# Softmax sums divided out behind the output projection, or on ScalarE, in place of a reciprocal spread by TensorE

## The chip, the cores and the metric

One Trainium2 chip, one core of it. The metric is the device time in microseconds of one execution of the whole program. TensorE (PE) does the matrix products, VectorE (DVE), ScalarE (ACT) and GpSimd (POOL) the element-wise work, SyncE (SP) issues most transfers. Each engine runs its own instructions in order and waits on semaphores.

## The reference, cut to what matters

Eight stages on x of 2 x 256 x 512 with a context of 2 x 512 x 512, each adding tanh(gate) times its result to x. Three of them are the attentions that the change touches:

```
# first (l1x): 32 query heads, 8 key/value heads of 128, q and k rms-normed, keys = context + x (768)
# second (l2x): 32 / 8 heads of 128, rotary q and k, keys = context (512), a mask is added
# third (l3x): 16 / 4 heads of 96, keys = context + x (768)
attn = softmax(q @ k.T * scale)
out  = attn @ v
x    = x + tanh(g) * (out @ Wo)
```

The others are a quantised product, a small LoRA mixture, a sparse row network, a gated LoRA and three routed experts.

## The kernel before, in words

All products that must keep fp32 accuracy are made of bf16 pairs: each operand is split into a high and a low part, and `three` (L31 to L33) issues high x high, one low part at a time. So whatever becomes an operand of TensorE needs a copy to its high part (ScalarE, as a rule) and a subtraction to its low part (VectorE or GpSimd).

One class, `Attention`, writes all three attentions as one software pipeline over slots s. A *unit* u is one query head of a group of four, for 128 of the 256 queries: 128 rows of scores. Four units with the same keys and rows make a *quad* q; eight units (one key/value head of one batch element) make a *half* H; 16 a *round* (one set of weights). The first and the second attention have 128 units, 32 quads; the third 64 units, 16 quads. In slot s each engine runs, in a fixed order written out in `tensor`, `scalar`, `vector`, `gpsimd`: the scores of unit s, the probabilities of unit s or near it, the value product of the quad that began 12 slots ago, its output product some 7 slots later, and a piece of the projections (q, k, v) of a half to come. Semaphores carry everything between engines; `self.wait(engine, semaphore, n)` waits for a count.

What a unit passes through: scores into PSUM (TensorE; 2 score buffers, 3 in the second attention), maximum (VectorE, `dve_max`; in the second attention it also adds the mask, writes the scores into a buffer E, and a second instruction negates the maximum), exponential with its sum (ScalarE, `act_exp`, L677, into one of three buffers E), high part (`act_prob`, L685), low part (GpSimd, `pool_prob`, L926), a 32x32 block transpose (VectorE, `dve_blocks`, L873), and per quad 16 transfers that finish the transposition (SyncE, `sp_quad`, L1021).

What a quad passes through, and the change is about:

- `dve_recip` (L865) takes the reciprocals of the four sums, `pe_recip` (L545) spreads them: four fp32 transposes of a broadcast column into PSUM bank 4, so that they lie in the layout of the output. `act_recip` (L690) copies that to SBUF.
- `pe_values` (L533 to L535) makes (probabilities x values) transposed, in the same bank 4.
- `dve_output` (L882) multiplies the two, `act_output_high` (L697) and `pool_output_low` (L931) split the result.
- `pe_output` makes the product with Wo, all four heads accumulated in bank 5, which the key turns (`pe_turn`) use too in the first and third attention.
- `dve_add` (L887) adds gate x bank 5 to x, once per quad.

The projections are made in pieces of six or twelve products, some in each slot (`job_pieces`), in banks 6 and 7 by turns; ScalarE takes the high parts (`act_block`), VectorE the low parts (`dve_block`), and a bank is free behind the latter (`job_dve`). Per round the weights are split: three parts of q, k, v and two of Wo. In the first attention the key rows are also rescaled: squares (ScalarE), sums (VectorE), factors (GpSimd, L951), rescaling (ScalarE, `act_key_rows`, L649), transposes (TensorE, L500).

## Time and profile before

| | |
|---|---|
| median of 3 runs | 1761.68 us (1759.55 to 1762.87) |
| the profiled execution | 1760.03 us, span of the profile 1758.2 us |
| mean granted TensorE clock | 0.965 of full speed |
| TensorE, weight load, VectorE, ScalarE, GpSimd busy | 90%, 55%, 63%, 59%, 63% of the span |
| first attention | 98.8 to 716.3 us |
| second attention | 836.5 to 1334.9 us |
| third attention | 1371.6 to 1662.4 us |

Times in the profile are microseconds from the start of the span, "mean ns" that of one instruction. L12 is line 12 of the kernel. A row of the timeline is start, length, engine, line, operation, what it writes and reads, how many were merged and, in brackets, how long the engine was idle before it and what ended that. Consecutive TensorE products overlap in the records, so the distance of their starts is what one costs. The engine name with a q (SPq) is the queue that issues transfers. Some TensorE records are missing.

### The profile page before, as it was taken

To read this page: it belongs to the slowest core of one execution; us is meant where nothing else is said; L and a number is where in the kernel's file an instruction comes from. 1 tells how busy PE (TensorE), PEld (TensorE's weight loads), DVE (VectorE), ACT (ScalarE), POOL (GpSimd) and SP (SyncE) were. 2 spreads that over 40 slices of the span, in tenths; PEclk is the share of its full clock that TensorE was granted. 3 is DMA by queue.
4 is the path that set the end of the run, shared out by engine and by line. 5 is a ranking of instruction groups with operands and counts; after the bars stand their busy time and mean duration, and the time that the engine had idled before them with its cause. 6 is when DMAs were issued, how large, how long until landed. Compare 5 with 4: busy or idle time off the path is not lost. (4 is left out here: it accounts for less than half of the span.)

```text
span 1758.2 us, 27806 instructions
## 1 busy us (share of the span) xinstructions
PE 1579.7 (90%) x9749; PEld 966.7 (55%) x9880; DVE 1101.3 (63%) x2061; ACT 1039.0 (59%) x1874; POOL 1103.3 (63%) x782
## 2 busy tenths in 40 slices
PE   2788999999999999699789999999986899999778
PEld 0365666666666654344545555555533777675433
DVE  7446666666666666582577777777753576566464
ACT  1338878787787876331366666566651287667361
POOL 6527768677686777433477876687651276747461
PEclk9898999999999999899999999999998899999988
DMA  3214555464553546410245543554342156556520
GB/s 120 114 61 100 118 114 150 82 157 106 122 148 80 119 105 140 167 42 1 102 109 134 136 124 87 134 135 96 78 115 70 46 129 141 110 103 128 119 120 24
DMA packets 245610, 188.32 MB, mean 107 GB/s; under 512 B 23728, under 2 KB 237104, under 8 KB 238304
## 3 DMA queue, kind: packets, MB, share of 16 engines
q1 hardware_dynamic: 241104, 148.27, 36.2%
q10 hardware_dynamic: 4368, 38.28, 5.9%
q8 instruction: 79, 1.29, 0.3%
q14 instruction: 59, 0.48, 0.1%
HBM read 76.35 MB, written 1.05 MB: 44 GB/s over the span
## 5 line engine op out<-in xcount | busy, mean ns | idle before, releaser
L926 POOL TENSOR_TENSOR l1x_probs<-l1x_exp,l1x_probs 128x768 bf16<-128x768 f32 x128 | 233.0, 1828 | 89.6 <-ACT l1x_probs L685 89.5
L926 POOL TENSOR_TENSOR l2x_probs<-l2x_exp,l2x_probs 128x512 bf16<-128x512 f32 x128 | 163.5, 1281 | 69.8 <-ACT l2x_probs L685 69.7
L677 ACT ACTIVATE l1x_exp<-psum,l1x_exp_bias,l1x_q_scale 128x768 f32<-128x768 f32 x128 | 126.6, 989 | 113.2 <-DVE l1x_exp_bias L856 112.8
L31 PE MATMUL psum<-round_weights_hi,context_T_hi 128*128 128x256 bf16 (+1 forms) x640 | 173.8, 272 | 9.7 <-PEq L1467 6.1
L677 ACT ACTIVATE l2x_exp<-l2x_exp,l2x_exp_bias 128x512 f32<-128x512 f32 x128 | 92.3, 721 | 152.7 <-DVE l2x_exp_bias L850 152.0
L854 DVE TENSOR_REDUCE l1x_score_max<-psum 128x1 f32<-128x768 f32 x128 | 121.9, 952 | 92.6 <-PE psum L33 92.6
L32 PE MATMUL psum<-round_weights_lo,context_T_hi 128*128 128x256 bf16 (+1 forms) x640 | 173.8, 272 | 0.0
L33 PE MATMUL psum<-round_weights_hi,context_T_lo 128*128 128x256 bf16 (+1 forms) x640 | 173.7, 271 | 0.0
L936 POOL TENSOR_TENSOR round_weights_lo<-round_weights,round_weights_hi 128x1024 bf16<-128x1024 f32 (+1 forms) x60 | 124.1, 2072 | 67.1 <-ACT round_weights_hi L710 67.0
L926 POOL TENSOR_TENSOR l3x_probs<-l3x_exp,l3x_probs 128x768 bf16<-128x768 f32 x64 | 116.4, 1823 | 48.5 <-ACT l3x_probs L685 48.4
L873 DVE STREAM_TRANSPOSE l1x_prob_blocks<-l1x_probs 128x768 f32<-128x768 f32 x128 | 124.2, 970 | 28.4 <-POOL l1x_probs L926 28.2
L685 ACT ACTIVATE l1x_probs<-l1x_exp 128x768 bf16<-128x768 f32 x128 | 137.1, 1071 | 1.0
L846 DVE CUSTOM_DVE_ANT_0 l2x_exp<-psum,l2x_mask 128x512 f32<-128x512 f32 x128 | 87.5, 683 | 54.1 <-PE psum L33 51.5
L873 DVE STREAM_TRANSPOSE l2x_prob_blocks<-l2x_probs 128x512 f32<-128x512 f32 x128 | 90.1, 705 | 30.2 <-POOL l2x_probs L926 24.7
L32 PE MATMUL psum<-round_weights_lo,x_normed_T_hi 128*128 128x256 bf16 (+2 forms) x320 | 100.1, 313 | 7.2 <-DVE x_normed_T_lo L165 6.8
L31 PE MATMUL psum<-x_normed_T_hi,round_weights_hi 128*128 128x256 bf16 (+1 forms) x384 | 105.2, 274 | 1.5 <-DVE l3x_v_lo L782 0.8
L33 PE MATMUL psum<-x_normed_T_hi,round_weights_lo 128*128 128x256 bf16 (+1 forms) x384 | 105.1, 274 | 0.0
L32 PE MATMUL psum<-x_normed_T_lo,round_weights_hi 128*128 128x256 bf16 (+1 forms) x384 | 105.0, 274 | 0.0
L31 PE MATMUL psum<-round_weights_hi,x_normed_T_hi 128*128 128x256 bf16 (+2 forms) x317 | 98.9, 312 | 6.4 <-issue 3.9
L33 PE MATMUL psum<-round_weights_hi,x_normed_T_lo 128*128 128x256 bf16 (+2 forms) x320 | 100.0, 312 | 0.0
L685 ACT ACTIVATE l2x_probs<-l2x_exp 128x512 bf16<-128x512 f32 x128 | 99.1, 774 | 1.2
L859 DVE TENSOR_REDUCE l3x_exp_bias<-psum 128x1 f32<-128x768 f32 x64 | 61.0, 954 | 61.6 <-PE psum L33 61.3
(379 smaller groups left out, 4748.2 us busy)
## 6 DMA issues: line engine op xcount, KB each, us to landing
l1x_pT<-l1x_prob_blocks SPq DMA_DIRECT2D x512, 96.0 KB, 2.3
l2x_pT<-l2x_prob_blocks SPq DMA_DIRECT2D x512, 64.0 KB, 2.0
l3x_pT<-l3x_prob_blocks SPq DMA_DIRECT2D x256, 96.0 KB, 2.3
round_weights<-l_qkv_dram ACTq DMA_DIRECT2D x12, 1536.0 KB, 6.1
l1x_wo_raw<-l_wo_dram ACTq DMA_DIRECT2D x7, 1024.0 KB, 8.3
l2x_wo_raw<-l_wo_dram ACTq DMA_DIRECT2D x7, 1024.0 KB, 8.4
round_weights<-l_qkv_dram SPq DMA_DIRECT2D x4, 1536.0 KB, 11.8
l3f_w_raw<-l_w_dram SPq DMA_DIRECT2D x6, 1024.0 KB, 13.0
```

What stands on the lines that cost most here:

```text
L31: pe.matmul(out, lh, rh, start=first, stop=False)
L32: pe.matmul(out, lh, rl, start=False, stop=False)
L33: return pe.matmul(out, ll, rh, start=False, stop=last)
L677: act.activation(E[:], E[:] if self.rope else c.ps[:, lo:hi], ACT.Exp, bias=self.bias[:, i:i + 1], scale=scale, accum_out=self.sums[:, i:i ...
L685: act.activation(high, self.E[u % 3][:], ACT.Copy).then_inc(self.p_hi, 1)
L846: dve.tensor_tensor_reduce(out=self.E[u % 3][:], in0=c.ps[:, lo:hi], in1=self.mask[:, H % 2 * 2 + t, :], scale=1.0, scalar=-3.0e38, op0=AL ...
L854: dve.reduce_max(top, c.ps[:, lo:hi], AX.X).then_inc(self.max_done, 1)
L859: dve.reduce_max(bias, c.ps[:, lo:hi], AX.X, negate=True).then_inc(self.bias_done, 1)
L873: dve.transpose(out=self.blocks[q % 2][:, :, u % 4, :], in_=self.probs[u % 3][:].rearrange("p (j b) -> p j b", b=32)).then_inc(self.p_bloc ...
L926: pool.tensor_tensor(low, self.E[u % 3][:], high, ALU.subtract).then_inc(self.p_lo, 1)
L936: pool.tensor_tensor(self.qkv[1][:, :, cols], self.qkv_raw[:, :, cols], self.qkv[0][:, :, cols], ALU.subtract).then_inc(self.qkv_lo, 1)
```

## The change

The spread of the reciprocals (`pe_recip`, `act_recip`) is gone in all three attentions, and with it the scaling of the output. ScalarE now reads the value product from bank 4 for the high part, VectorE (no longer GpSimd) makes the low part.

- First and third attention: the output is left unscaled, Wo's product is made per head (head 0 in bank 4, heads 1 to 3 in bank 5; in the last 7 quads banks 6, 7 and 5 by turns), and VectorE adds each head to x by itself, with gate / sum as its factor (`dve_scale`, `dve_add`). Each product waits for the add that empties its bank, each add for the one before.
- Second attention: ScalarE multiplies the exponentials by their reciprocal (`act_scale`), one unit behind the exponential; high part, low part and block transpose follow one slot later. Wo's heads still accumulate in one bank; the last three quads have one each. The maximum is written negated at once.
- Around it the order moves: how many pieces of projection stand in a slot, where turns, weight splits and rescaled key rows stand, and in the second attention the query weights are split by row chunk.

The diff, cut (left out: declarations of semaphores and buffers, the order of splits in `split_parts` and `act_weights`, moves within `vector` and `gpsimd`):

```diff
-        self.END = self.U + self.PV + 10
-        self.job_pieces = (3, 2, 4, 1, 3, 2, 4, 1) if latents else (3, 3, 2, 0, 3, 3, 2, 0)
-        self.block_slots = (1, 3, 5, 6, 8) if latents else (1, 3, 5, 7)
-        self.turn_slots = (9, 10, 13) if rope else (9, 13)
+        self.END = self.U + self.PV + 9
+        self.job_pieces = (2, 2, 4, 2, 2, 2, 4, 2) if latents else (3, 3, 2, 0, 3, 3, 2, 0)
+        self.block_slots = (2, 3, 5, 6, 8) if latents else (1, 3, 5, 7)
+        self.turn_slots = (9, 11, 13) if rope else (9, 13)
         self.turn_bank = 3 if rope else 5
         self.pv_pieces = (2, 2, 2, 0) if latents else (2, 2, 0, 0)
         self.pv_last = 2 if latents else 1
+        self.heads_of_wo = (7, 7, 8, 8) if rope else (7, 7, 8, 9)
+        self.wo_splits = {0: 0, 1: 1} if rope else {0: 0, 2: 1}
+        self.qkv_splits = {0: 0, 4: 1, 5: 2} if rope else {0: 0, 3: 1, 5: 2}
+        self.SCALED = 0 if rope else self.Q
+        self.OPEN = self.Q - (self.TAIL if rope else self.FREE)
...
+    def scaled(self, u):
+        return u >= 4 * self.SCALED
+    def recips(self, q):
+        return min(q, self.SCALED) + 4 * max(q - self.SCALED, 0)
+    def adds(self, q, h):
+        return GROUP * q + h + 1 if q < self.SCALED else GROUP * self.SCALED + q - self.SCALED + 1
+    def units_at(self, s):
+        return [u for u in (s - 1, s) if 0 <= u < self.U and u + self.scaled(u) == s]
+    def heads_at(self, s):
+        out = []
+        for q in range(self.Q):
+            for h in range(GROUP):
+                if 4 * q + self.PV + self.heads_of_wo[0 if q >= self.Q - self.TAIL else h] == s:
+                    out.append((q, h))
+        return out
+    def open_index(self, q, h):
+        return GROUP * (q - self.OPEN) + h
+    def wo_bank(self, q, h):
+        if self.rope:
+            return q % self.TAIL if q >= self.OPEN else 5
+        if q >= self.OPEN:
+            return (6, 7, 5)[self.open_index(q, h) % 3]
+        return 5 if h else 4
...
-        self.wait(pe, self.max_done if self.rope else self.exp_done, u - self.SLOTS + 1)
+        self.wait(pe, self.bias_done if self.rope else self.exp_done, u - self.SLOTS + 1)
...
-            self.wait(pe, self.recip_saved, q + 1)
+            self.wait(pe, self.o_lo, q)
+            if not self.rope:
+                self.wait(pe, self.x_done, self.adds(min(q - 2, self.OPEN - 1), 0))
...
-    def pe_recip(self, pe, q):
-        self.wait(pe, self.recip_done, q + 1)
-        self.wait(pe, self.o_made, q)
-        for h in range(GROUP):
-            i = (4 * q + h) % self.UNITS
-            last = pe.transpose(self.c.bank(4, P, self.HD, at=h * P),
-                                self.recip[:, i:i + 1].to_broadcast([P, self.HD]), self.c.ident[:])
-        last.then_inc(self.recip_made, 1)
     def pe_output(self, pe, q, h, s):
         c, HD = self.c, self.HD
         if h == 0:
             self.wait(pe, self.o_lo, q + 1)
-            self.wait(pe, self.x_done, q)
-            if not self.rope:
+        if self.rope:
+            if h == 0 and q < self.OPEN:
+                self.wait(pe, self.x_done, q)
+            elif h == 0 and q == self.OPEN:
+                self.wait(pe, self.bias_done, self.U)
+        elif q < self.OPEN:
+            if h == 0:
+                self.wait(pe, self.o_lo, min(q + 2, self.Q))
+                self.wait(pe, self.x_done, self.adds(q - 1, 0))
+            else:
+                self.wait(pe, self.x_done, self.adds(q, h - 1) if h > 1 else self.adds(q - 1, GROUP - 1))
+            if h == 1:
                 self.wait(pe, self.turn_lo, self.turns_by(s))
-            if self.norm:
+            if h == 1 and self.norm:
                 self.wait(pe, self.q_summed, min((s + 2) // 8 + 1, self.H))
+        else:
+            k = self.open_index(q, h)
+            if k == 0:
+                self.wait(pe, self.job_dve, self.NBLK * self.H)
+            self.wait(pe, self.x_done, self.adds(self.OPEN, 0) + k - 3 if k > 2 else self.adds(self.OPEN - 1, GROUP - 1))
+            if k == 2:
+                self.wait(pe, self.turn_lo, self.XN * self.H)
+            if k == 2 and self.norm:
+                self.wait(pe, self.q_summed, self.H)
         if h % 2 == 0:
             self.wait(pe, self.wo_lo, 2 * (q // 4) + h // 2 + 1)
-        last = three(pe, c.bank(5), [o[0:HD, h * P:(h + 1) * P] for o in self.oT[q % 2]],
-                     [w[0:HD, h, :] for w in self.wo], h == 0, h == GROUP - 1)
-        if h == GROUP - 1:
-            last.then_inc(self.wo_made, 1)
+        three(pe, c.bank(self.wo_bank(q, h)), [o[0:HD, h * P:(h + 1) * P] for o in self.oT[q % 2]],
+              [w[0:HD, h, :] for w in self.wo], h == 0 or q < self.SCALED,
+              h == GROUP - 1 or q < self.SCALED)\
+            .then_inc(self.wo_made, 1)
...
-            if s % 4 == 0:
-                for q in self.quad_at(s, self.PV + 8):
-                    self.pe_output(pe, q, 2, s)
-                    self.pe_output(pe, q, 3, s)
-            else:
+            if self.rope and s % 4 == 0:
+                for q, h in self.heads_at(s):
+                    self.pe_output(pe, q, h, s)
+            if s % 4:
                 self.pe_value_pieces(pe, s)
             for k, at in enumerate(self.turn_slots):
                 for H in self.half_at(s, at):
                     self.pe_turn(pe, H, k, s)
-            for p in self.pieces_at(s):
-                if p == first_x:
-                    ln.tensor_turn(pe)
-                    ln.wait_parts(pe)
-                self.pe_piece(pe, p)
+            heads = self.heads_at(s) if not self.rope or s % 4 else []
+            pieces = self.pieces_at(s)
+            ahead = len(pieces) // 2 if s % 4 == 3 and not self.rope else len(pieces)
+            for p in pieces[:ahead]:
+                self.pe_next_piece(pe, p, ln)
             if s % 4 == 0:
                 self.pe_value_pieces(pe, s)
-            for q in self.quad_at(s, self.PV - 1):
-                self.pe_recip(pe, q)
-            for q in self.quad_at(s, self.PV + 7):
-                self.pe_output(pe, q, 0, s)
-                self.pe_output(pe, q, 1, s)
+            for q, h in heads[:1]:
+                self.pe_output(pe, q, h, s)
+            for p in pieces[ahead:]:
+                self.pe_next_piece(pe, p, ln)
+            for q, h in heads[1:]:
+                self.pe_output(pe, q, h, s)
...
+        self.wait(act, *((self.p_scaled, u + 1 - 4 * self.SCALED) if self.scaled(u) else (self.exp_done, u + 1)))
         self.wait(act, self.p_blocks, u - 2)
         high, _ = self.word_parts(self.probs[u % 3][:])
         act.activation(high, self.E[u % 3][:], ACT.Copy).then_inc(self.p_hi, 1)
-    def act_recip(self, act, q):
-        self.wait(act, self.recip_made, q + 1)
-        act.activation(self.recip_sb[0:self.HD, :], self.c.bank(4, BANK, self.HD), ACT.Copy)\
-           .then_inc(self.recip_saved, 1)
+    def act_scale(self, act, u):
+        E, i = self.E[u % 3], u % self.UNITS
+        self.wait(act, self.recip_done, self.SCALED + u + 1 - 4 * self.SCALED)
+        act.activation(E[:], E[:], ACT.Copy, scale=self.recip[:, i:i + 1]).then_inc(self.p_scaled, 1)
     def act_output_high(self, act, q):
-        self.wait(act, self.o_made, q + 1)
-        self.wait(act, self.wo_made, q - 1)
-        act.activation(self.oT[q % 2][0][0:self.HD, :], self.o_sb[0:self.HD, :], ACT.Copy).then_inc(self.o_hi, 1)
-    def piece_cols(self, part):
-        return slice(*((0, self.KW), (self.KW, self.KW + 2 * self.HD), (self.KW + 2 * self.HD, self.W))[part])
+        self.wait(act, self.pv_done, q + 1)
+        self.wait(act, self.wo_made, GROUP * (q - 1))
+        made, (high, _) = self.output_target(q)
+        act.activation(high, made, ACT.Copy).then_inc(self.o_hi, 1)
...
+            if 0 <= s - 1 < self.U and self.scaled(s - 1):
+                self.act_scale(act, s - 1)
+            for q in self.quad_at(s, self.PV + self.pv_last):
+                self.act_output_high(act, q)
             for k, at in enumerate(self.turn_slots):
                 for H in self.half_at(s, at):
                     self.act_turn(act, H, k)
             for j, at in enumerate(self.block_slots[:self.KVB] if self.rope else self.block_slots):
                 for H in self.half_at(s, at):
                     self.act_block(act, H, j)
+            self.act_weights(act, s)
+            for u in self.units_at(s):
+                self.act_prob(act, u)
             if self.norm:
-                for H in self.half_at(s, 8):
+                for H in self.half_at(s, 7):
                     self.act_key_rows(act, H)
-            for q in self.quad_at(s, self.PV - 1):
-                self.act_recip(act, q)
-            self.act_weights(act, s)
-            if 0 <= s < self.U:
-                self.act_prob(act, s)
-            for q in self.quad_at(s, self.PV + self.pv_last):
-                self.act_output_high(act, q)
...
-                                     scale=1.0, scalar=-3.0e38, op0=ALU.add, op1=ALU.max,
-                                     accum_out=top).then_inc(self.max_done, 1)
-            self.wait(dve, self.max_done, u + 1)
-            dve.tensor_scalar(bias, top, -1.0, None, ALU.mult).then_inc(self.bias_done, 1)
+                                     scale=-1.0, scalar=3.0e38, op0=ALU.add, op1=ALU.min,
+                                     accum_out=bias).then_inc(self.bias_done, 1)
...
+    def dve_recip_of(self, dve, u):
+        i = u % self.UNITS
+        self.wait(dve, self.exp_done, u + 1)
+        dve.reciprocal(self.recip[:, i:i + 1], self.sums[:, i:i + 1]).then_inc(self.recip_done, 1)
+    def scale_col(self, q, h):
+        i = (4 * q + h) % (2 * self.UNITS)
+        return self.scale[:, i:i + 1]
+    def dve_scale(self, dve, q):
+        at = 4 * q % (2 * self.UNITS)
+        self.wait(dve, self.recip_done, q + 1)
+        dve.tensor_scalar(self.scale[:, at:at + 4], self.recip[:, 0:4], self.c.gates[:, self.gate:self.gate + 1], None,
+                          ALU.mult).then_inc(self.scale_done, 1)
...
-    def dve_output(self, dve, q):
-        made = self.c.bank(4, BANK, self.HD).rearrange("p (i h b) -> p h i b", i=4, h=GROUP)
-        scale, out = (v[0:self.HD, :].rearrange("p (h i b) -> p h i b", i=4, h=GROUP) for v in (self.recip_sb, self.o_sb))
-        self.wait(dve, self.pv_done, q + 1)
-        self.wait(dve, self.o_lo, q)
-        dve.tensor_tensor(out, made, scale, ALU.mult).then_inc(self.o_made, 1)
-    def dve_add(self, dve, q):
+    def dve_output_low(self, dve, q):
+        made, (high, low) = self.output_target(q)
+        self.wait(dve, self.o_hi, q + 1)
+        dve.tensor_tensor(low, made, high, ALU.subtract).then_inc(self.o_lo, 1)
+    def dve_add(self, dve, q, h):
         c, t = self.c, q % 4
-        self.wait(dve, self.wo_made, q + 1)
-        dve.scalar_tensor_tensor(c.x[:, t, :], c.bank(5), c.gates[:, self.gate:self.gate + 1], c.x[:, t, :],
+        self.wait(dve, self.wo_made, GROUP * q + h + 1)
+        if q >= self.SCALED:
+            scale = c.gates[:, self.gate:self.gate + 1]
+        else:
+            self.wait(dve, self.scale_done, q + 1)
+            if h:
+                self.wait(dve, self.x_done, self.adds(q, h - 1))
+            scale = self.scale_col(q, h)
+        dve.scalar_tensor_tensor(c.x[:, t, :], c.bank(self.wo_bank(q, h)), scale, c.x[:, t, :],
                                  ALU.mult, ALU.add).then_inc(self.x_done, 1)
+    def adds_at(self, s):
+        return [(q, h) for q, h in self.heads_at(s) if h == GROUP - 1 or q < self.SCALED]
...
+            late = self.adds_at(s - 1) if s % 4 != 2 or self.rope else []
+            for q, h in late[1:] if s % 4 == 0 and not self.rope else late:
+                self.dve_add(dve, q, h)
             if 0 <= s < self.U:
                 self.dve_max(dve, s)
-            if 0 <= s - 2 < self.U:
-                self.dve_blocks(dve, s - 2)
-            for q in self.quad_at(s, 5):
-                self.dve_recip(dve, q)
+            if s % 4 == 3 and not self.rope:
+                for q, h in self.adds_at(s)[:1]:
+                    self.dve_add(dve, q, h)
             if self.norm:
                 for H in self.half_at(s, 6):
                     self.dve_key_sums(dve, H)
+            for u in self.units_at(s - 2):
+                self.dve_blocks(dve, u)
+            for q in self.quad_at(s, 5):
+                if q < self.SCALED:
+                    self.dve_recip(dve, q)
+            if 0 <= s - 1 < self.U and self.scaled(s - 1):
+                self.dve_recip_of(dve, s - 1)
+            for q in self.quad_at(s, 6):
+                if q < self.SCALED:
+                    self.dve_scale(dve, q)
             for q in self.quad_at(s, self.PV + self.pv_last):
-                self.dve_output(dve, q)
-            for q in self.quad_at(s, self.PV + 9):
-                self.dve_add(dve, q)
+                self.dve_output_low(dve, q)
+            if s % 4 == 1 and not self.rope:
+                for q, h in self.adds_at(s):
+                    self.dve_add(dve, q, h)
...
-    def pool_output_low(self, pool, q):
-        high, low = (o[0:self.HD, :] for o in self.oT[q % 2])
-        self.wait(pool, self.o_hi, q + 1)
-        pool.tensor_tensor(low, self.o_sb[0:self.HD, :], high, ALU.subtract).then_inc(self.o_lo, 1)
```

## Rows read from the trace of the kernel before

**Rows 1.** The page, part 1: busy time by engine over the span.
```profile
PE 1579.7 (90%) x9749; PEld 966.7 (55%) x9880; DVE 1101.3 (63%) x2061; ACT 1039.0 (59%) x1874; POOL 1103.3 (63%) x782
```

**Rows 2.** Busy time by stretch, the middle of each attention; last: clock, DMA, GB/s.
```profile
178.00:690.00 512.00, 499.59 (x3433) 325.64 (x3488) 332.31 (x552) 402.19 (x714) 382.44 (x244) 1.00 0.52 119
911.00:1306.00 395.00, 384.39 (x2133) 215.62 (x2172) 286.52 (x754) 256.82 (x498) 292.96 (x226) 0.99 0.46 115
1446.00:1635.00 189.00, 185.66 (x1245) 124.90 (x1244) 120.62 (x166) 134.19 (x231) 125.65 (x75) 1.00 0.58 122
```

**Rows 3.** Reciprocals of the three attentions' middles: lengths, first and last start.
```profile
L865 DVE RECIPROCAL l1x_exp_recip<-l1x_exp_sums x24: 133/135/136, 200.8 to 623.3; 128x4 f32<-128x4 f32 x24
...
L865 DVE RECIPROCAL l2x_exp_recip<-l2x_exp_sums x23: 133/135/136, 921.9 to 1236.3; 128x4 f32<-128x4 f32 x23
...
L865 DVE RECIPROCAL l3x_exp_recip<-l3x_exp_sums x9: 134/135/138, 1454.4 to 1589.8; 128x4 f32<-128x4 f32 x9
```

**Rows 4.** TensorE in order of time, four transposes and what follows them.
```profile
943.16 0.60 PE L545 MATMUL psum<-identity,l2x_exp_recip 128*128 128x128 f32 x4
943.60 0.38 PE L31 MATMUL psum<-l2x_wo_hi,l2x_oT_hi 128*128 128x512 bf16 x1
```

**Rows 5.** What TensorE waited for: us in total, times, longest.
```profile
PE psum L500 <- ACT l1x_key_rows L649: 11.6, 5, 4.2
...
PE psum L545 <- DVE x_normed L882: 10.5, 13, 1.6
...
PE psum L31 <- DVE l1x_v_lo L782: 2.7, 8, 0.5
```

**Rows 6.** All engines in order of time, end of the second attention.
```profile
1302.48 19.05 SPq L1021 DMA_DIRECT2D l2x_pT<-l2x_prob_blocks  x29
...
1322.99 0.40 PE L533 MATMUL psum<-l2x_pT,l2x_v_hi 128*128 128x512 bf16 x1 [2.79 <-DMA l2x_pT<-l2x_prob_blocks]
...
1327.36 0.38 PE L31 MATMUL psum<-l2x_wo_hi,l2x_oT_hi 128*128 128x512 bf16 x1 [1.49 <-issue]
...
1331.01 0.38 PE L31 MATMUL psum<-l2x_wo_hi,l2x_oT_hi 128*128 128x512 bf16 x1 [0.89 <-issue]
```

**Rows 7.** The last exponentials of the first attention.
```profile
L677 ACT ACTIVATE l1x_exp<-psum,l1x_exp_bias,l1x_q_scale x13: 991/992/993, 650.2 to 686.1; 128x768 f32<-128x768 f32 x13
```

**Rows 8.** VectorE's groups, 178 to 690 us: count, busy, mean ns, idle before.
```profile
L873 DVE STREAM_TRANSPOSE l1x_prob_blocks<-l1x_probs 128x768 f32<-128x768 f32 x117 | 113.5, 970 | 27.2 <-POOL l1x_probs L926 27.0 <-issue 0.2
L854 DVE TENSOR_REDUCE l1x_score_max<-psum 128x1 f32<-128x768 f32 x116 | 110.5, 953 | 88.6 <-PE psum L33 88.6
L856 DVE TENSOR_SCALAR l1x_exp_bias<-l1x_score_max,l1x_q_scale 128x1 f32<-128x1 f32 x116 | 24.8, 214 | 4.1
...
L887 DVE SCALAR_TENSOR_TENSOR x_state<-psum,gates,x_state 128x512 f32<-128x512 f32 x27 | 19.4, 717 | 0.0
```

**Rows 9.** ScalarE's groups, 911 to 1306 us, and GpSimd's low part of the page.
```profile
L685 ACT ACTIVATE l2x_probs<-l2x_exp 128x512 bf16<-128x512 f32 x115 | 89.0, 774 | 1.0
L677 ACT ACTIVATE l2x_exp<-l2x_exp,l2x_exp_bias 128x512 f32<-128x512 f32 x114 | 82.3, 722 | 137.2 <-DVE l2x_exp_bias L850 136.5
...
L697 ACT ACTIVATE l2x_oT_hi<-x_normed 128x512 bf16<-128x512 f32 x29 | 17.5, 602 | 0.0
...
L926 POOL TENSOR_TENSOR l2x_probs<-l2x_exp,l2x_probs 128x512 bf16<-128x512 f32 x128 | 163.5, 1281 | 69.8 <-ACT l2x_probs L685 69.7
```

**Rows 10.** All engines in order of time, key rows of a half, first attention.
```profile
161.02 1.35 POOL L951 TENSOR_TENSOR l1x_k_scale<-l1x_k_mean,minus_half 128x6 f32<-128x6 f32 x1
...
167.65 0.71 ACT L649 ACTIVATE l1x_key_rows<-l1x_k_raw,l1x_k_scale 128x128 f32<-128x128 f32 x2
```

**Rows 11.** All engines in order of time, end of the first attention.
```profile
708.96 0.69 DVE L882 TENSOR_TENSOR x_normed<-psum,x_normed 128x512 f32<-128x512 f32 x1 [3.31 <-PE psum L535]
...
710.39 1.16 POOL L931 TENSOR_TENSOR l1x_oT_lo<-x_normed,l1x_oT_hi 128x512 bf16<-128x512 f32 x1 [6.99 <-ACT l1x_oT_hi L697]
...
715.19 0.75 DVE L887 SCALAR_TENSOR_TENSOR x_state<-psum,gates,x_state 128x512 f32<-128x512 f32 x1 [2.89 <-PE psum L33]
```

68 lines of the change are left out of this document (38 added, 30 removed).

## The prediction, written before the changed kernel ran

> **What bounds the kernel now.** I read the page first, then the stretches, then the waits, then single instructions. The page gives TensorE 90% of the span, the others near 60% [rows 1]. An average over eight stages says little, so I cut the steady middles of the three attentions out: TensorE is busy 97.6%, 97.3% and 98.2% there at the full clock, while ScalarE has 79%, 65% and 71%, VectorE 65%, 73% and 64%, GpSimd 75%, 74% and 66% [rows 2]. So TensorE's queue is the pace. The reciprocal of each quad (four units) is a clean ticker: 24 of them lie 18.37 us apart in the first attention ((623.3 - 200.8) / 23), 23 lie 14.29 us apart in the second, 9 lie 16.93 us apart in the third [rows 3]. Whatever leaves TensorE's queue shortens those periods by what it took, if no other engine's work for one quad comes near them.
>
> **What leaves TensorE.** Per quad, pe_recip issues four fp32 transposes. The profile shows them overlapping what follows, so starts count, not lengths: 943.16 to 943.60 is 0.44 us from their start to the next instruction, although "busy" says 0.60 [rows 4]. There are 32 + 32 + 16 = 80 quads, and in 13 places TensorE waits ahead of the transposes for VectorE's scaling (L882) of the quad before, 10.5 us in all [rows 5]. Full removal would be 80 x 0.44 = 35.2 us and up to 10.5 of waits.
>
> Not all of it comes through. Near the end of an attention there are no more projections to fill TensorE, and another thing sets the pace. In the second one SyncE's queue issues 29 transfers in 19.05 us without a break, 0.66 us each, 10.5 for a quad, and TensorE waits 2.79 us for them [rows 6]. In the first the 13 last exponentials lie (686.1 - 650.2) / 12 = 3.0 us apart, 12.0 for a quad [rows 7]. With the change VectorE alone needs nearly that: maximum 0.953, bias 0.214 and block transpose 0.970, about 1.97 without their overlap, four times; four adds at 0.72 with their hand-over; low part, reciprocal, gate product: 11.8 us [rows 8]. The third attention is alike. So I count the 0.44 for 28 + 28 + 12 quads: 68 x 0.44 = **29.9 us gained**. Most L882 waits lie in the same last quads, where the time is set elsewhere; of the 10.5 us I take a quarter, **2.5**.
>
> **What is added to VectorE (first and third).** Three more adds per quad, 0.717 us each, and a 128x4 product; the output scaling, 0.69, is replaced by the low part from the same PSUM bank, and I count it the same [rows 11]. VectorE has 332.3 of 512 us, 11.9 of 18.37 per quad; with 3 x 0.717 [rows 8] and some 0.15 for the product it is 14.2 of 17.93, 79%. That fits, but each add is now a hand-over. Wo of head 1 to 3 shares bank 5, so TensorE may start head 2 only behind the add of head 1, and head 3 behind head 2's; head 0 goes to bank 4, between two uses of it by the value products. The order puts half a slot to a slot (4.5 us) between each add and its reader, and VectorE waits some 1 us for heads 0 and 3. What can be late next is a projection: its two banks are freed by VectorE at the end of the slot, and such waits stand already (2.7 us in 8) [rows 5]. Queued behind a late add are maximum and block transpose, and so the exponential; scores may run only one unit ahead of it. Bounds: nothing, if the slack holds, to 0.44 per quad (all the gain) if it does not. I take **3 us lost** over both, from the size of the 0.3 to 0.5 us waits that are there.
>
> **What is added to ScalarE (second).** 128 passes over 128x512. Their cost is not in the trace: a copy SBUF to SBUF took 0.602 (L697), the strided one 0.774 (L685), the exponential 0.722 [rows 9]. With a scale from a column I take 0.72, between 0.60 and 0.78. Per quad that is +2.9, less 0.6 for the copy of act_recip: ScalarE goes from 256.8 / 395 x 14.29 = 9.3 to 11.6 of 13.85 us, 84%. It stays under the pace, in order. The Trainium skill ("VectorE: DVE Perf Modes", section on the TRN2 errata) gives ScalarE 224 cycles plus one per element from SBUF to SBUF, at 1.2 GHz; its 0.61 us for 512 elements agrees with the 0.602 of L697 [rows 9]. By that the quad would hold 0.4 us less ScalarE work and neither sum nor bound would move.
>
> The chain is what could bite: the high part of a unit now comes one slot later, behind reciprocal, the next exponential, scaling and whatever turn, block or weight split stands in that slot. Three E buffers give each unit three slots (3 x 3.46 us) from its maximum to the end of GpSimd's low part. One slot goes until the next unit's maximum; from there I count 0.75 for it, exponential 0.8, scaling 0.7, copy 0.7, low part 1.28 [rows 9] and signals, some 4.5 us, and allow 2 for turn, block or split, against two slots of 6.9. It holds, with little left where GpSimd has a weight split too. VectorE would stall, and behind it a projection. Bounds 0 to 12.3 (all the gain there); I take **3 us lost**. On VectorE the negation goes and a reciprocal per unit comes, both of one column: nothing. GpSimd loses its L931 everywhere, 1.16 us per quad [rows 11], which was hidden but at the ends.
>
> **Moved work.** The key rows of the first attention are rescaled at the end of slot 7 and no longer behind slot 8's exponential and query block. The factors were written by 162.4 and the rescaling began at 167.65 [rows 10]; in the new place it starts near 165.2. TensorE waits 11.6 us in 5 places for it [rows 5]. At 2 to 2.5 us each I take **5 gained**. The other shifts (splits by chunk, projections 2,2,4,2, turn slots 9, 11, 13) trade places among work that is hidden behind TensorE: nothing, plus or minus 2.
>
> **Ends.** In the second attention Wo of quad 30 starts at 1327.36, 1.5 us late, since VectorE's add of quad 29 stood behind the output scaling of quad 31, and Wo of quad 31 waits 0.9 for an add [rows 6]. With three banks and no add in front, both go: **2.4 gained**. In the first, the product of the last quad ends near 708.9, L882 follows at 708.96 and the last add starts at 715.19 [rows 11]. New: high part 0.63, low part 0.69 give 710.5, then eight adds at about 0.78 with the wait on each other give 716.7, against 715.9. **0.8 lost**, twice. The start of that last product is bound by SyncE's transfers and doesn't move.
>
> **Sum.** 29.9 + 2.5 + 5 + 2.4 - 3 - 3 - 1.6 = 32.2 us. The profiled execution took 1760.0 (span 1758.2): 1727.8. The runs' median is 1761.7, 1.6 above it, so I say **1729**.
>
> **Rivals.**
> 1. *All of it comes through.* No new stall, most waits of L882 go: 35.2 + 8 + 5 + 2.4 = 51, less 5 at the VectorE-paced ends, 1713. For it: the other engines' idle shares. Against it: in-order queues with one slot of slack.
> 2. *The second attention gives its gain back.* ScalarE's longer chain paces its splits and turns; its 12.3 + 2.4 go to nothing and the first and third save 18 to 20: 1742. For it: ScalarE at 84%, and the 136.5 us that its exponentials wait for VectorE [rows 9] are waits in which it can't work ahead.
> 3. *The adds gate TensorE (slower).* Place: Wo of heads 2 and 3 and the turn behind head 3, in 48 quads. Each exposed hand-over would cost an add and its signals, some 0.8 us. The gain of about 36 us is gone from 0.75 us per quad on, that is when one hand-over of three is exposed every time; with two exposed it is +40: about 1765 to 1800. For it: the bank must be read before the next head. Against it: VectorE waits 88.6 us for scores in the middle of the first attention [rows 8], so it is ahead, not behind.
> 4. *It doesn't do what it says* (the spread remains in part, or is hidden anyway). TensorE is the pace, so a removed instruction can't have been hidden. Chance near nothing.
>
> **Numbers.** My sum (1721 to 1737) 0.50; rival 1 (1706 to 1721) 0.18; rival 2 (1737 to 1752) 0.22; small gain or none 0.03; rival 3 0.07. The measurement of this kernel tells 0.2%, 3.5 us. The range for 8 in 10 reaches into rivals 1 and 2: 1713 to 1749; the likeliest case alone spans 1721 to 1737. Faster 0.91, same 0.02, slower 0.07.
>
> **What would show it.** No L545 group; periods of a quad near 17.9, 13.85 and 16.5 us; TensorE still above 96% in the middles; ScalarE near 84% in the second; the key-row waits near 6 us; VectorE near 79% in the first. I am wrong if TensorE waits for x_state or for VectorE's blocks in every quad, if a 128x512 scaling takes well over 0.78, or if a middle's TensorE share falls below 95%.

## The result, and the profile of the changed kernel

The changed kernel took **1750.69 us** (median of 4, 1749.28 to 1755.03) and the kernel before 1760.85 beside it (4, 1759.55 to 1762.87): ratio 0.9945, 95% interval 0.9925 to 0.9966, 10 us faster. Forecast were 1729 and a range of 1713 to 1749. The sign was right; two thirds of the gain did not come, and the time lies outside the range. Three executions in the comparison of experiments 1 to 4, two of the kernel before and one of experiment 2, ran slow at a granted clock of 0.56 to 0.92; the ratios leave them out, the medians don't.

The profiled execution took 1755.03 us, the highest of its four, with a span of 1753.2 against 1758.2. The page, part 1, beside [rows 1]:

```profile
PE 1559.2 (89%) x9560; PEld 931.2 (53%) x9560; DVE 1203.4 (69%) x2221; ACT 1075.4 (61%) x1922; POOL 1013.7 (58%) x702
```

320 fewer weight loads (PEld), four for each of the 80 quads: the transposes are gone. TensorE's own records fell by 189 only, as some are missing in the trace before. Next the middles of the attentions (columns as in [rows 2]), cut a little shorter, as the attentions now begin and end earlier:

```profile
178.00:670.00 492.00, 484.84 (x3343) 310.59 (x3341) 391.93 (x655) 380.98 (x674) 345.48 (x212) 0.99 0.54 122
900.00:1290.00 390.00, 368.80 (x2033) 199.27 (x2031) 268.43 (x717) 305.06 (x573) 257.74 (x194) 1.00 0.47 115
1440.00:1627.00 187.00, 184.29 (x1227) 123.09 (x1226) 151.06 (x219) 129.65 (x223) 112.71 (x63) 1.00 0.60 125
```

TensorE is busy 98.5%, 94.6% and 98.6%. In the second attention it no longer is the pace alone, although no other engine is near full: ScalarE has 78%. The ticker is as in [rows 3]; in the second attention the reciprocals now come per unit, so four of them are a quad:

```profile
L933 DVE RECIPROCAL l1x_exp_recip<-l1x_exp_sums x25: 132/134/136, 198.1 to 623.8; 128x4 f32<-128x4 f32 x25
...
L939 DVE RECIPROCAL l2x_exp_recip<-l2x_exp_sums x90: 117/121/124, 911.9 to 1229.5; 128x1 f32<-128x1 f32 x90
...
L933 DVE RECIPROCAL l3x_exp_recip<-l3x_exp_sums x7: 132/135/135, 1484.9 to 1583.8; 128x4 f32<-128x4 f32 x7
```

Periods of a quad: (623.8 - 198.1) / 24 = 17.74, (1229.5 - 911.9) / 89 x 4 = 14.27, and (1583.8 - 1484.9) / 6 = 16.48 us, where there were 18.37, 14.29 and 16.93. Forecast were 17.93, 13.85 and 16.5. The first and third are as forecast or better; the second did not move. What TensorE waits for now (us in total, times, longest), beside [rows 5]:

```profile
PE psum L31 <- POOL l2x_wo_lo L1044: 13.6, 10, 3.4
...
PE psum L580 <- DMA l2x_pT<-l2x_prob_blocks: 10.5, 3, 4.6
PE psum L31 <- POOL round_weights_lo L1038: 9.7, 9, 2.5
...
PE psum L31 <- DVE l3x_v_lo L852: 6.8, 3, 4.5
...
PE psum L31 <- DVE l1x_v_lo L852: 5.8, 2, 2.9
PE psum L31 <- DVE l1x_oT_lo L965: 5.4, 2, 3.5
...
PE psum L545 <- ACT l1x_key_rows L711: 2.6, 2, 1.7
```

The key rows fell from 11.6 to 2.6 us and the waits for L882 went. New are waits for the low parts of weights (GpSimd, second attention) and for the low part of the values in one or two early places of the first and third.

To see where the time went I cut each span at the layer norms, and each attention at the starts of its exponentials: 16 units are a round. Lengths in us of the profiled executions, worked out from the start times in the trace ("removal alone" is experiment 1 and "two repairs" experiment 9, both below; "last exponential" is its start, "last value product" its end):

```
                                   before   after   removal alone   two repairs
first attention                    617.4    606.4   609.2           598.0
  its first round                  63.31    63.68   64.8            58.03
  a steady round                   73.46    70.82   71.72           70.62
  last exponential to next norm    30.15    33.03   29.94           32.76
  last value product to next norm  7.35     8.30    7.34            8.31
second attention                   498.4    502.1   486.9           492.4
  its first round                  48.09    50.09   47.19           49.02
  a steady round                   57.17    56.99   55.43           55.65
  its last 16 units                42.42    43.43   40.82           42.04
  last exponential to next norm    31.36    33.16   32.72           33.04
  last value product to next norm  8.98     6.29    8.99            6.29
third attention                    290.8    294.7   288.9           287.9
  its first round                  46.99    53.41   46.13           46.56
  a steady round                   67.68    65.96   65.93           65.95
  last exponential to next norm    31.14    33.28   31.11           33.28
  last value product to next norm  7.62     8.29    7.62            8.29
```

So the first attention won 11 us, the second lost 3.7 and the third lost 3.9, although its steady rounds are 1.7 shorter. This profile is of the slowest of the four executions. In experiments 2, 3, 5 and 6, whose first and third attentions are the same code, the first took 601.9 to 606.9 us and the third 287.9 to 297.1.

A steady round repeats within 0.05 us in an execution. First rounds, last units and ends differ by 2 to 5 us between executions of the same code: the first round of the first attention took 63.68 here and 61.15 in the second experiment, the last 16 units of the third 46.1 here and 48.8 in the sixth. The granted clock goes with it: 1.00 over those 46.1 us and 0.97 over those 48.8. So differences there count only where a wait goes with them, or where many executions agree.

The ends come apart at the last value product. From there to the next norm the first and third attention lost 0.95 and 0.67 us and the second gained 2.7, in every profile of the changed form alike. But that product itself now ends later behind the last exponential: 24.7 us in place of 22.8, 26.9 in place of 22.4 and 25.0 in place of 23.5. In the second attention the scaling stands between them. GpSimd's last low part, in the kernel before and in the changed one:

```profile
1305.54 1.28 POOL L926 TENSOR_TENSOR l2x_probs<-l2x_exp,l2x_probs 128x512 bf16<-128x512 f32 x1 [2.77 <-ACT l2x_probs L685]
```

```profile
1300.10 1.27 POOL L1033 TENSOR_TENSOR l2x_probs<-l2x_exp,l2x_probs 128x512 bf16<-128x512 f32 x1
```

It ended 3.3 us behind the start of the last exponential (1303.5) and now 7.7 behind it (1293.7), so the last transfers and the value product behind them come later too; in [rows 6] TensorE had waited 2.79 us for them:

```profile
1316.06 0.44 PE L580 MATMUL psum<-l2x_pT,l2x_v_hi 128*128 128x512 bf16 x1 [4.55 <-DMA l2x_pT<-l2x_prob_blocks]
```

### The profile page after: what moved, and what is told of

Same layout as the page of the kernel before. It is cut to its first block and busy times, and to the rows that moved or that the text cites. A ratio compares the mean times of both kernels' runs of the same rounds, so it can differ in the third digit from the quotient of the medians.

```text
span 1753.2 us, 27576 instructions
## 1 busy us (share of the span) xinstructions
PE 1559.2 (89%) x9560; PEld 931.2 (53%) x9560; DVE 1203.4 (69%) x2221; ACT 1075.4 (61%) x1922; POOL 1013.7 (58%) x702
## 3 DMA queue, kind: packets, MB, share of 16 engines
q8 instruction: 77, 1.26, 0.3%
HBM read 76.35 MB, written 1.05 MB: 44 GB/s over the span
## 5 line engine op out<-in xcount | busy, mean ns | idle before, releaser
L739 ACT ACTIVATE l2x_exp<-l2x_exp,l2x_exp_bias 128x512 f32<-128x512 f32 x128 | 91.8, 717 | 96.0 <-DVE l2x_exp_bias L916 94.6
L977 DVE SCALAR_TENSOR_TENSOR x_state<-psum,l1x_gate_over_sum,x_state 128x512 f32<-128x512 f32 x128 | 95.2, 744 | 45.4 <-PE psum L33 43.3
L739 ACT ACTIVATE l3x_exp<-psum,l3x_exp_bias 128x768 f32<-128x768 f32 x64 | 57.5, 899 | 71.2 <-DVE l3x_exp_bias L927 71.2
```

Source lines behind the costliest of these rows:

```text
L739: act.activation(E[:], E[:] if self.rope else c.ps[:, lo:hi], ACT.Exp, bias=self.bias[:, i:i + 1], scale=scale, accum_out=self.sums[:, i:i ...
L977: dve.scalar_tensor_tensor(c.x[:, t, :], c.bank(self.wo_bank(q, h)), scale, c.x[:, t, :], ALU.mult, ALU.add).then_inc(self.x_done, 1)
```

## The experiments

Each was timed in five rounds beside the kernel before; ratios are to that kernel, with 95% intervals. Edits of experiments 2 to 11 are to the changed kernel.

**1. The removal alone: 1733.16 us, 0.984 (0.9825 to 0.9855).** The kernel before without the four transposes, ScalarE's copy of them and their waits; VectorE still multiplies, by whatever its buffer holds.

```
-            self.wait(pe, self.recip_saved, q + 1)
+            self.wait(pe, self.o_made, q)
...
-            for q in self.quad_at(s, self.PV - 1):
-                self.pe_recip(pe, q)
...
-            for q in self.quad_at(s, self.PV - 1):
-                self.act_recip(act, q)
```

> The kernel before with the four transposes per quad and their copy to SBUF left out, nothing added: VectorE scales the output by whatever lies in the buffer, so the output is not the reference's. It prices what was removed. The predicted sum had 68 x 0.44 = 29.9 us plus 2.5 of waits, so 1725 to 1731. If the ends eat more than I thought (transfers and VectorE set the pace there), 1735 to 1740. A saving near 10 us would mean that the spread itself was nearly hidden and that my reading of TensorE as the pace was wrong.

Some 28 us (25 to 31) by the ratio, a little less than the 30 to 36 that I expected. A steady round, four quads, fell by 1.74 us (73.46 to 71.72, 57.17 to 55.43, 67.68 to 65.93): 0.435 a quad for the 0.44 of the sum, in all three. So the price of a transpose group was right, and the change's other parts together cost (0.9945 - 0.984) x 1761 = 18 us, net of what they gain.

**2. The second attention as before: 1744.66 us, 0.9899 (0.9878 to 0.992).**

```
-        l2x = Attention(core, "l2x", 4, 8, 128, False, a["l2_qkv"], rope=True)
+        l2x = AttentionOld(core, "l2x", 4, 8, 128, False, a["l2_qkv"], rope=True)
```

> The changed kernel with the second attention written as before: spread, output scaling, old order; the first and third as changed. In the two traces the second attention took 498.4 us before and 502.1 after. Theory (late weight splits on GpSimd and ScalarE eat the gain): 1746 to 1748, the second attention at 498 to 499 us. Rival (the difference is noise of the fills and ends): no change, 1750 to 1751.

The second attention took 498.1 us, as in the kernel before, and the whole was some 8 us faster than the change by the ratios, (0.9945 - 0.9899) x 1761. The new form in the second attention thus gains nothing. In the profiles it accounts for 4.0 of those 8 us; the rest is within the intervals and the scatter of first rounds and ends.

**3. GpSimd's weight splits ahead of its turns: 1752.12 us, 0.9947 (0.993 to 0.9965).** One candidate for the new waits on weights was their place in GpSimd's queue.

```
                     self.pool_query_scale(pool, H)
+            qkv, wo = self.split_parts(s)
+            for r, part in qkv:
+                self.pool_split_qkv(pool, r, part)
+            for r, part in wo:
+                self.pool_split_wo(pool, r, part)
             if self.rope:
```

> The changed kernel; only GpSimd's order within a slot differs in the second attention: weight splits ahead of the additions for rotated keys and queries, so the low parts of weights come 0.8 to 1.3 us earlier. Theory (TensorE waits 0.84 and 0.80 us per round for l2x_wo_lo and round_weights_lo, since they stand behind those additions): both waits go in the 6 steady rounds, period of a round from 57.0 to 55.4, total 1740 to 1743. Rival (ScalarE's longer chain is the pace of the round; the splits are late because their high parts are): the waits move to query rows or scores, the round stays above 56.7, total within 2 us of 1750.7.

No change. The second attention took 502.9 us and its steady round 57.35. The waits only changed places: in a steady round the one for the Wo split fell from 0.84 to 0.50 us and the one for the projection's rose from 0.80 to 1.39. The order within a slot is not the cause.

**4. Block 0 handed over a slot earlier: 1741.71 us, 0.9875 (0.986 to 0.989).**

```
-        self.block_slots = (2, 3, 5, 6, 8) if latents else (1, 3, 5, 7)
+        self.block_slots = (1, 3, 5, 6, 8) if latents else (1, 3, 5, 7)
```

> The changed kernel; in the first and third attention the first block of keys and values of a half is split one slot earlier again (slot 1, not 2), as before the change. Theory (that slot is why TensorE waits 2.9 + 2.9 us in the first and 1.75 + 4.5 us in the third attention's first round for v_lo, and the clock then falls to half for 3.4 to 6.8 us): the fills lose these waits, third attention's first round from 53.4 to about 48, total 1738 to 1744. Rival (VectorE is simply too full with the adds and block transposes, wherever the block stands): waits of like size reappear on v_lo or oT_lo, total 1749 to 1753, and the steady round of the first attention grows above 70.8.

The third attention's first round went from 53.41 to 46.51 us, the first's from 63.68 to 58.96. TensorE's waits for the low part of the values, 6.8 and 5.8 us in the changed kernel (above), are here:

```profile
PE psum L31 <- DVE l3x_v_lo L852: 1.6, 2, 1.1
...
PE psum L31 <- DVE l1x_v_lo L852: 1.3, 1, 1.3
```

9.7 us of waits gone, and some 12 us of time by the ratios. The granted clock over the third attention's first round rose from 0.94 to 1.00. All kept profiles agree: with the late block (the changed kernel, experiments 2, 3, 5, 6 and 7) the first rounds of the first and third attention took 61.15 to 63.70 and 48.57 to 53.41 us, with the early one (4 and 8 to 11) 58.02 to 59.06 and 46.13 to 46.56. By the medians of these that is 3.6 and 4.9 us, and 0.2 in each steady round of the first: some 10 us. The third attention as a whole still took 293.5 us here, since its last 16 units took 50.2 at a granted clock of 0.93.

The slot was moved in a steady schedule, where it costs next to nothing. In the first round the next projection waits for the bank that the block has to leave, and TensorE, which works in order, waits with it.

**5. Weight splits spread over more slots: 1759.72 us, 0.9995 (0.9986 to 1.0005).**

```
-        self.qkv_splits = {0: 0, 4: 1, 5: 2} if rope else {0: 0, 3: 1, 5: 2}
+        self.qkv_splits = {0: 0, 1: 1, 4: 2} if rope else {0: 0, 3: 1, 5: 2}
```

> The changed kernel; in the second attention the two splits of the query weights (parts 1 and 2) stand at steps 1 and 4 of the round instead of 4 and 5, so that five weight splits no longer stand in neighbouring slots. Theory (a jam: from 1022 to 1036 us of the run with the splits ahead GpSimd has no idle time, four splits of 2.13 us and the low parts of probabilities one behind the other, and TensorE waits for the last of them): the waits for round_weights_lo and l2x_wo_lo in the steady rounds fall below 0.3 us a round, the round from 57.0 to 55.4 to 55.7, total 1738 to 1743. Rival (ScalarE's extra pass is the bound of the round): the round stays above 56.7, total 1749 to 1752.

My theory fell. I had read the waits on weights as splits that crowd each other; spread, they cost 9 us more, and TensorE's wait for the Wo splits rose from 13.6 to 20.7 us, 2.36 in a steady round:

```profile
PE psum L31 <- POOL l2x_wo_lo L1044: 20.7, 11, 3.5
```

In the steady rounds the wait for the projection's splits (0.80 us) went, but the round grew to 58.18. My next reading was that the weights are late because the queues ahead of them are.

**6. A fourth E buffer in the second attention: 1744.15 us, 0.9906 (0.9893 to 0.9919).**

```
+        self.NE = 4 if rope else 3
...
-            self.wait(dve, self.p_lo, u - 2)
-            dve.tensor_tensor_reduce(out=self.E[u % 3][:], in0=c.ps[:, lo:hi], in1=self.mask[:, H % 2 * 2 + t, :],
+            self.wait(dve, self.p_lo, u - self.NE + 1)
+            dve.tensor_tensor_reduce(out=self.E[u % self.NE][:], in0=c.ps[:, lo:hi], in1=self.mask[:, H % 2 * 2 + t, :],
```

> The changed kernel; the second attention has four buffers E for the exponentials instead of three, so that VectorE's maximum with mask of a unit needs the low part of the unit four before it, not three. Theory (my prediction's chain: the unit's life in E is too long and VectorE stalls on GpSimd, 28.5 us in the changed kernel, which delays all behind it): these waits go below 5 us, and TensorE's round falls from 57.0 towards 56. Rival (the waits are hidden, the jam of splits alone costs TensorE): the 28.5 us go, the round stays within 0.2 of 57.0, total 1749 to 1752.

What VectorE's masked maximum (it writes E) waited for, in the changed kernel:

```profile
its engine sat idle before it (us, times) until:
  POOL l2x_probs L1033: 28.5, 29
  PE psum L33: 1.9, 2
```

and with four buffers (the code stands one line lower):

```profile
its engine sat idle before it (us, times) until:
  PE psum L33: 1.9, 2
```

The round fell from 56.99 to 55.65, 0.2 above the removal alone, and the attention from 502.1 to 491.8. TensorE's waits for weights in all, where the changed kernel had 13.6 and 9.7:

```profile
PE psum L31 <- POOL l2x_wo_lo L1045: 9.9, 5, 3.4
...
PE psum L31 <- POOL round_weights_lo L1039: 7.2, 8, 2.4
```

In a steady round the wait for the Wo split (0.84 us) is gone and the one for the projection's fell from 0.80 to 0.47. So the three buffers are the cause of the steady rounds' loss. Of the 15.2 us that the attention lies above the removal alone they give back 10.3; the other 4.9 lie in the first round (1.8), the last 16 units (1.2) and smaller pieces, where most of the waits that are left stand, and no run takes them apart.

In order of time, VectorE and then GpSimd in one round of the changed kernel:

```profile
1014.94 0.68 DVE L916 CUSTOM_DVE_ANT_0 l2x_exp<-psum,l2x_mask 128x512 f32<-128x512 f32 x1
...
1019.47 0.68 DVE L916 CUSTOM_DVE_ANT_0 l2x_exp<-psum,l2x_mask 128x512 f32<-128x512 f32 x1
...
1022.13 0.69 DVE L916 CUSTOM_DVE_ANT_0 l2x_exp<-psum,l2x_mask 128x512 f32<-128x512 f32 x1 [1.30 <-POOL l2x_probs L1033]
```

```profile
1018.60 2.15 POOL L1038 TENSOR_TENSOR round_weights_lo<-round_weights,round_weights_hi 128x1024 bf16<-128x1024 f32 x1 [2.27 <-ACT round_weights_hi L780]
1020.69 1.30 POOL L1033 TENSOR_TENSOR l2x_probs<-l2x_exp,l2x_probs 128x512 bf16<-128x512 f32 x1
...
1025.32 2.14 POOL L1044 TENSOR_TENSOR l2x_wo_lo<-l2x_wo_raw,l2x_wo_hi 128x1024 bf16<-128x1024 f32 x1 [0.86 <-ACT l2x_wo_hi L788]
1027.41 1.28 POOL L1033 TENSOR_TENSOR l2x_probs<-l2x_exp,l2x_probs 128x512 bf16<-128x512 f32 x1
```

ScalarE in the slot ahead of that:

```profile
1017.00 0.57 ACT L728 ACTIVATE l2x_qT_hi<-psum 128x512 bf16<-128x512 f32 x1
1017.48 1.04 ACT L780 ACTIVATE round_weights_hi<-round_weights 128x1024 bf16<-128x1024 f32 x1
1018.42 0.77 ACT L747 ACTIVATE l2x_probs<-l2x_exp 128x512 bf16<-128x512 f32 x1
```

A weight split takes ScalarE 1.04 us and then GpSimd 2.15; the probabilities' low part stands behind it and ends at 1021.99, and the maximum of three units later starts at 1022.13. The two engines' delays add in one slot. From the maximum of the next unit, 1014.94, to 1021.99 are 7.05 us, where the prediction had two slots of 3.46, 6.9, to spend. My reading of the rest, which fits the waits above but which no run takes apart: a late maximum makes the exponential late, and with it the next split, for which TensorE waits.

**7. TensorE kept busy ahead of the last value product: 1750.2 us, 0.9938 (0.9924 to 0.9951).** TensorE makes 12 or 18 products that nobody reads, where it waits for the last transposed probabilities.

```
+            if q == self.Q - 1:
+                self.wait(pe, self.bias_done if self.rope else self.exp_done, self.U)
+                self.wait(pe, self.turn_lo, self.XN * self.H)
+                for _ in range(18 if self.rope else 12):
+                    pe.matmul(c.bank(3 if self.rope else 0), c.ones16[:], c.xT[0][:, 0, :], start=True, stop=True)
```

> The changed kernel; before the last value product of each attention TensorE makes 12 (second: 18) products of 128x512 into a free bank that nothing reads, 2.6 (3.9) us, inside the 2.9, 4.6 and 3.2 us for which it waits there for transfers. Theory (the wait itself is set by SyncE's queue, but the granted clock falls to half behind it for some 3.4 us, which lengthens the last value products from 4.1 to 5.7 us): no half-clock stretch there, each end 1.5 to 1.7 us shorter, total 1745 to 1747. Rival (the clock falls for another reason or the ends are set by VectorE's eight adds anyway): ends unchanged, total 1750 to 1752.

The reason to try it: in the changed kernel TensorE waits at the end of the first attention and then works at half clock (two windows, then single products):

```profile
687.00:690.00 3.00, 0.57 (x3) 0.08 (x1) 2.08 (x3) 0.00 (x0) 0.00 (x0) 1.00 0.41 82
690.00:694.00 4.00, 3.57 (x11) 1.31 (x12) 0.00 (x0) 0.00 (x0) 0.00 (x0) 0.71 0.00 0
```

```profile
690.43 0.40 PE L580 MATMUL psum<-l1x_pT,l1x_v_hi 128*128 128x512 bf16 x1 [2.85 <-DMA l1x_pT<-l1x_prob_blocks]
...
691.91 0.63 PE L580 MATMUL psum<-l1x_pT,l1x_v_hi 128*128 128x512 bf16 x1
692.34 0.63 PE L581 MATMUL psum<-l1x_pT,l1x_v_hi 128*128 128x512 bf16 x1
...
695.43 0.39 PE L580 MATMUL psum<-l1x_pT,l1x_v_hi 128*128 128x512 bf16 x1
695.66 0.39 PE L581 MATMUL psum<-l1x_pT,l1x_v_hi 128*128 128x512 bf16 x1
```

The products start 0.43 apart after the wait and 0.23 apart at full clock (2.4 GHz granted, 1.2 before). With the extra products the windows to 698 us show a granted clock of 1.00:

```profile
687.00:690.00 3.00, 2.93 (x13) 1.24 (x13) 0.00 (x0) 0.00 (x0) 0.00 (x0) 1.00 0.00 0
690.00:694.00 4.00, 3.84 (x17) 1.37 (x15) 2.10 (x3) 0.60 (x1) 0.00 (x0) 1.00 0.00 0
```

The ends took 31.2 and 30.8 us in place of 33.0 and 33.2 in the first two attentions; the third's stayed 33.3. The total didn't move by what can be measured, so of the clock only the stretch is shown, not a gain. In the first attention the last value product ended 22.9 us behind the last exponential, as it had before the change (22.8), so there the half clock fits the 1.9 us by which it was late.

**8. Early block and the second attention as before: 1736.0 us, 0.9856 (0.9842 to 0.987).** Edits 2 and 4 together.

> Both repairs that need no new idea: first block early in the first and third attention, and the second attention as before the change. If the two effects add (7.5 us and 9 to 12 us under the changed kernel's 1750.7): 1730 to 1734, with stages of 598 to 600, 498 and 283 to 288 us. If both act on the same fills and clock falls, 1738 to 1741.

The attentions took 600.6, 497.9 and 287.2 us. The ratio lies 0.89% under the changed kernel's, where the two edits alone had taken 0.46% and 0.70%: they add up within the intervals, though the time lies 2 us above what I expected.

**9. Early block and four E buffers: 1728.86 us, 0.9819 (0.9799 to 0.984).** Edits 4 and 6 together.

> The changed kernel with the two repairs together: block 0 of a round handed over one slot earlier (slots 1, 3, 5, 6, 8) and four E buffers in the second attention. Theory (the two losses are separate: the late block costs the first and third attentions, the E buffers the second): the gains add up. Alone they gave 9.0 us (1741.7) and 6.5 us (1744.2), so about 1735; second attention near 492 us with rounds near 55.65, third with a first round near 46.5 and no waits on l3x_v_lo. Rival (what one of them gains is lost again, in half clock at the ends or as a new wait): the time stays at or above 1741.

34 us faster by the medians of its comparison (1762.67), 32 by the ratio: faster than both kernels, and by the number what I had forecast for the change (more on that number below). The gains add up or a little more: the two alone took 0.70% (0.9945 - 0.9875) and 0.39% off the changed kernel's ratio, together 1.26%, each uncertain by some 0.2 to 0.3. By stage: first attention 598.0, second 492.4, third 287.9 us.

**10. The same, with TensorE kept busy: 1728.18 us, 0.9813 (0.9797 to 0.9828).** Edits 7 and 9 together.

> As the run before it, with 12 or 18 products that nobody reads ahead of the last value product of each attention, which fill TensorE's waits there. Theory (the granted clock falls to 0.5 at the ends after such waits and stays there through the first products of the end, which costs each end about 2 us): 3 to 5 us less than without them, so about 1731; end of the first attention near 31, of the second near 31. Rival (the end is bounded by the chain of ScalarE, VectorE and the last adds, not by the products' clock): within 2 us of the kernel without them, as the ends' gain in the changed kernel did not show in the total.

The three ends took 31.2, 32.5 and 31.9 us in place of 32.8, 33.0 and 33.3, and again the total shows nothing. The rival's number holds, its reason is not shown: the ends did get shorter. In the profiled execution the last 16 units of the third attention took 48.8 us in place of 46.1, at a granted clock of 0.97, which alone takes back 2.7 us.

**11. The gate product on ScalarE: 1730.55 us, 0.9828 (0.9811 to 0.9845).** As 9, with the product below; VectorE's next reciprocals now wait until ScalarE has read the ones before.

```
+    def act_gate(self, act, q):
+        at = 4 * q % (2 * self.UNITS)
+        self.wait(act, self.recip_done, q + 1)
+        act.activation(self.scale[:, at:at + 4], self.recip[:, 0:4], ACT.Copy,
+                       scale=self.c.gates[:, self.gate:self.gate + 1]).then_inc(self.scale_done, 1)
```

> As the first of these, with the gate product of 4 columns (48 of them, line 950) on ScalarE in place of VectorE. The product took 0.19 us alone and up to 1.68 us while a GpSimd instruction ran, 19.0 us in all where 48 times 0.19 would be 9.1. Theory (a VectorE product from SBUF to SBUF in float32 is held until the GpSimd instruction is done): no ScalarE instance of it lasts over 0.5 us, whatever GpSimd runs, and VectorE saves 19 us. If these holds are on the path that sets the end, the time falls by up to 5 us; rival, that VectorE is not the bound of the first and third attentions: within 2 us of the kernel without the move, or up to 3 us slower where ScalarE's probabilities come later by 0.2 us.

A steady round of the first attention rose from 70.62 to 70.98, so what ScalarE's product and that wait cost there was more than what VectorE saved. What the products' lengths show is told with the hardware below.

## Where the prediction was right and where it failed

- **Removed transposes, 29.9.** Right per quad: 0.435 us each in every steady round of experiment 1. With the L882 waits the sum had 32.4; experiment 1 gave 28 (25 to 31).
- **VectorE's load and hand-overs, 3 lost in the first and third.** Not found. The middle has 79.7% (forecast 79), the adds took 0.744 us (0.717 in the sum), and no wait of TensorE for an add was longer than 0.13. Rival 3 had no part in it. A steady round gained 2.64 us in the first attention and 1.72 in the third, where the transposes alone are worth 1.74. The 0.90 more in the first is a gain that the sum did not have: of a steady round there TensorE had waited 1.05 us in small pieces (0.29 for key rows, 0.34 for the low part of the values, 0.42 for nothing that the profile names); with the removal alone it still did, and in the changed kernel 0.05 are left.
- **Key rows, 5 gained.** Right in kind, too small in size: 9.0 us of waits went, against 13.1 that stayed in experiment 1.
- **E chain in the second attention, "It holds", 3 lost: failed.** The scaling took 0.706 (0.72 in the sum) and ScalarE's share was 78% (forecast 84), so no price was wrong. The chain was: the sum allowed 2 us for one extra item on one engine, 4.5 + 2 against 6.9. In the slot shown in experiment 6 there stand a turn (0.48 us by the starts) and a weight split (0.94) on ScalarE, and then the same split on GpSimd, so that the low part starts 1.5 us after ScalarE's copy has ended: 2.9 us in place of 2, and the chain takes 7.05. TensorE then waits 0.84 for the Wo split and 0.80 for the projection's in each round, 1.64 where 1.74 had been gained. This is what rival 2 forecast for the second attention; the trigger, a split in the slot, was named and under-sized. Experiment 6 shows it: 6.9 us by the ratios and 10.3 in the profiles come back with a fourth buffer.
- **"Moved work ... nothing, plus or minus 2": failed by as much or more.** The list of shifts does not even name block 0's slot, and it was judged by the steady state only. There the slot is all but free, but in the first rounds of the first and third attentions it costs 9.7 us of waits, some 10 to 12 in all (experiment 4). It was not among the rivals. That the median, 1750.7, fell into rival 2's share (1737 to 1752) is therefore luck: rival 2 alone came to 1742.
- **Ends, 1.6 lost and 2.4 gained.** Behind the last value product the terms were right: 0.95 and 0.67 us lost for 0.8 and 0.8, 2.7 gained for 2.4. The eight adds took 6.70 us, 0.84 each, for 0.78. What failed is "The start of that last product is bound by SyncE's transfers and doesn't move": measured from the last exponential, its end moved by 1.9, 4.5 and 1.5 us. In the second attention the scaling ahead of the last transfers fits that (the last low part alone comes 4.4 us later), in the first the half clock (experiment 7); for the third no run tells. The ends as a whole came 2.9, 1.8 and 2.1 us later in the profiled runs; the second end is open to scatter, since the old form took 31.4 to 33.7 us there in four profiles (the kernel before and experiments 1, 2 and 8).
- **The sum.** 1727.8 by terms, 1755.0 in the profiled execution, 1750.7 at the median. Without the two failed terms (experiment 9) the median is 1728.9, and that this meets the 1729 is in part luck. The span is 31.0 us shorter than before for the 32.2 of the sum. But the second attention gave 6.0 of it where the terms for it come to 11.7, the first and third together 22.3 for about 20.5, and 2.7 come from stages that the change does not touch. A slip in the prediction: rival 1's terms, 51 less 5, lead to about 1716 and not to 1713, which is also the lower end of the range.
- **The signs named ahead.** "A middle's TensorE share falls below 95%" came true in the second, 94.6%, and pointed to the right attention.

## What to carry to other kernels

Where a buffer ring joins three in-order engines, add for the worst slot each engine's extra item, not the average one, and compare with the ring's slack; an engine at 78% can still be late in every round. Price a moved hand-over in the first round, where nothing covers it, and not only in the steady one. Follow a longer chain to the last unit as well, where every step of it lies bare. When a pace-setter is removed cleanly and the gain fails to come, compare with the removal alone first: it gives the exact price per round and shows how much to look for.

## What the hardware showed beside this

The gate product (128x4, float32, from SBUF to SBUF) took 0.18 to 0.19 us in 29 of its 48 instances, but up to 1.68 us in the other 19. In order of time, VectorE and GpSimd of the changed kernel:

```profile
1424.99 1.80 POOL L1033 TENSOR_TENSOR l3x_probs<-l3x_exp,l3x_probs 128x768 bf16<-128x768 f32 x1 [1.25 <-ACT l3x_probs L747]
1425.15 1.68 DVE L950 TENSOR_SCALAR l3x_gate_over_sum<-l3x_exp_recip,gates 128x4 f32<-128x4 f32 x1
```

It starts 0.16 us after the GpSimd instruction and ends with it; another, 1411.59 to 1412.90, lies the same way against 1411.06 to 1412.88. So do all 19 long ones: each began while a GpSimd instruction ran and ended 0.02 to 0.03 us after it. On ScalarE (experiment 11) all 48 stayed alike, though 30 of them ran beside a GpSimd instruction:

```profile
L754 ACT ACTIVATE l1x_gate_over_sum<-l1x_exp_recip,gates x32: 283/285/297, 152.6 to 671.8; 128x4 f32<-128x4 f32 x32
L754 ACT ACTIVATE l3x_gate_over_sum<-l3x_exp_recip,gates x16: 283/285/297, 1391.6 to 1603.6; 128x4 f32<-128x4 f32 x16
```

The Trainium skill ("SBUF — State Buffer", section "SBUF: two separate sides") says that VectorE and GpSimd share one pair of ports under an exclusive lock, which a VectorE instruction in a two-port mode, or a GpSimd instruction, holds for its whole length, while ScalarE never waits for it; both readings agree with it. The 19.0 us of the 48 products, less 48 x 0.188, are 10 us on VectorE. Experiment 11 took them away and made the kernel no faster; since it also put 48 x 0.285 us on ScalarE, it shows that the trade is worth nothing here, and not that the 10 us cost nothing.
